# Two-layer graph attention on one core: the first layer's byte mask multiplied after the float16 split instead of before it

**Profiler page.** One profiled execution on the slowest core, in us unless ns is written; L12 is line 12 of the kernel. 1 busy time (PEld: TensorE's weight loads), 2 busy tenths in 40 slices (PEclk: granted clock), 3 DMA queues, 4 the chain that ended last, 5 costly groups with the idle time before them and its releaser, 6 DMA issues.

```text
span 3092.3 us, 96415 instructions
## 1 busy us (share of the span) xinstructions
PE 2927.6 (95%) x40717; PEld 2517.0 (81%) x40717; DVE 2730.3 (88%) x2726; ACT 1507.2 (49%) x2278; POOL 512.6 (17%) x460
## 2 busy tenths in 40 slices
PE   3999999999999999999959999999999999999994
PEld 3766777666677666677659999999999999999994
DVE  5899889999988999988979999989899998989992
ACT  6777777777777777777743020302112030210204
POOL 7033222333312333312210000000000000000000
PEclk7999999999999999999979999999999999999997
DMA  8867778877777878677222222323222223322220
GB/s 133 105 93 97 96 100 103 100 107 103 101 95 98 103 106 105 100 95 99 59 77 48 62 55 62 69 56 69 52 72 55 55 69 62 69 48 56 54 49 7
DMA packets 601363, 243.10 MB, mean 79 GB/s; under 512 B 545296, under 2 KB 562192, under 8 KB 601120
## 3 DMA queue, kind: packets, MB, share of 16 engines
q0 software_dynamic: 41376, 92.41, 25.8%
q1 hardware_dynamic: 538496, 138.71, 22.3%
q10 hardware_dynamic: 21248, 8.40, 1.4%
HBM read 293.87 MB, written 79.83 MB: 121 GB/s over the span
## 4 chain that ended last, share of the span: by engine, by line
PE 75%; DVE 15%; issue 3%; ACT 3%; POOL 2%; DMA 1%; SPq 0%; DVEq 0%; ACTq 0%; POOLq 0%
PE acc L1108 46%; PE acc L1093 14%; PE acc L1079 13%; DVE ep_sb L839 7%; DVE ep_sb L849 6%; ACT ep_sb L642 1%; PE aux L1169 1%; PE aux L1148 1%; DMA m_sb<-mask_scratch 1%; DVE oc L859 1%; PE aux L1158 1%; DVE es L798 0%; DMA mask_scratch<-in_adj_dram 0%; POOL v L441 0%; POOL rstd L431 0%
## 5 line engine op out<-in xcount | busy, mean ns | idle before, releaser
L1108 PE MATMUL acc<-v,ep_sb 128*128 (+1 forms) x24576 | 1417.0, 220 | 14.2 <-issue 14.2
L1108 PEld LDWEIGHTS acc<-v,ep_sb 128*128 128x128 f16 x24576 | 1414.6, 98 | 14.9 <-issue 14.6
L963 DVE SCALAR_TENSOR_TENSOR ep_sb<-v_raw,xT_hi,m_sb 128x1024 f32<-128x1024 f32 x1024 | 1257.7, 1281 | 101.4 <-PE acc L1108 97.0
L1093 PEld LDWEIGHTS acc<-v_raw,ep_sb 128*128 128x128 f16 x12288 | 737.6, 98 | 192.9 <-issue 61.9
L1093 PE MATMUL acc<-v_raw,ep_sb 128*128 128x129 f16 (+1 forms) x12288 | 794.1, 220 | 39.3 <-DVE ep_sb L839 39.1
L849 DVE TENSOR_TENSOR ep_sb<-ep_sb,m_sb 128x1024 f32<-128x1024 f32 x512 | 672.2, 1313 | 128.7 <-ACT ep_sb L642 126.0
L642 ACT ACTIVATE ep_sb<-acc,beta_n,beta_s 128x1024 f32<-128x1024 f32 x512 | 617.4, 1206 | 251.8 <-PE acc L1079 222.8
L839 DVE TENSOR_TENSOR ep_sb<-ep_sb 128x1024 f16<-128x1024 f32 x512 | 661.8, 1293 | 0.0
L650 ACT CAST ep_sb<-ep_sb 128x1024 f16<-128x1024 f32 x512 | 530.7, 1036 | 72.9 <-DVE ep_sb L849 67.9
L1079 PE MATMUL acc<-xT_hi,xT_lo 128*128 128x512 f16 x1024 | 388.4, 379 | 0.0
L1079 PE MATMUL acc<-xT_lo,xT_hi 128*128 128x512 f16 x1024 | 388.3, 379 | 0.0
(11 more groups left out here) (134 smaller groups left out, 1210.0 us busy)
## 6 DMA issues: line engine op xcount, KB each, us to landing
mask_scratch<-in_adj_dram POOLq DMA_DIRECT2D x64, 1024.0 KB, 15.5
v_raw<-weight_scratch POOLq DMA_DIRECT2D x8, 1024.0 KB, 7.2
v<-in_x_dram SPq DMA_DIRECT2D x8, 512.0 KB, 6.4
m_sb<-mask_scratch SPq DMA_TRANSPOSE x256, 4.2
xb<-in_x_dram ACTq DMA_DIRECT2D x16, 256.0 KB, 7.4
x_scratch<-xb POOLq DMA_DIRECT2D x16, 256.0 KB, 2.7
h_scratch<-hb POOLq DMA_DIRECT2D x16, 256.0 KB, 3.9
xT_hi<-h_scratch POOLq DMA_DIRECT2D x8, 512.0 KB, 5.2
```

The source lines that it names most:

```text
L963: ins = dve.scalar_tensor_tensor(out=p1[:, u, k, :], in0=w_pair[b % 2][:, k, :], scalar=c_pair[:, k, ds(jt, 1)], in1=mask_at(q, u), op0=AL ...
L1093: ins = pe.matmul(acc0(t), tile_columns(p_16[:, r, wh, s * BLK:(s + 1) * BLK], t), v0[:, ds((q * UNR + u) * (2 * VP) + vh * VP, VW)], star ...
L1108: ins = pe.matmul(acc1(i), p1_half[:, u, k, t * P:(t + 1) * P, 1 - wh], v1_16[:, ds(jt * 2 * HW + (2 * k + vh) * VP, VW)], start=(first an ...
```

**Starting point.**

| what | value |
|---|---|
| median of three runs | 3093.86 us (3093.01 to 3093.89) |
| the profiled execution, its time and its span | 3094.16 us, 3092.3 us |
| busy: PE, PEld, DVE, ACT, POOL | 95%, 81%, 88%, 49%, 17% of the span |
| chain that ended last, by engine | PE 75%, DVE 15%, issue 3%, ACT 3% |
| granted TensorE clock, 300 to 1500 us | 1.00 |
| mask products (L849) that ran from 600 to 1000 us | 143, so one pair in 400 / 143 = 2.80 us |
| TensorE's waits for the subtraction (L839) ahead of values (L1093) | 39.1 us |
| first layer's last pairs end | about 1550 us into the span |

**Reference program.**

```python
def _L0_gnn_ref(x, adj, beta):
    norm2 = jnp.linalg.norm(x, axis=1, keepdims=True)
    cos = beta * (x @ x.T) / (norm2 @ norm2.T + EPS)
    masked = cos + (1.0 - adj) * NEG
    P = jax.nn.softmax(masked, axis=1)
    return P @ x

def _L1_gnn_ref(x, adj, ff0_w, ff1_w, attn_w, g1, b1, g2, b2):
    ...
    for i in range(K):                                   # K = 2 heads
        h = x_norm @ ff0_w[i].T
        e = jax.nn.leaky_relu((h @ attn_w[i, :c])[:, None] + (h @ attn_w[i, c:])[None, :])
        atten = jax.nn.softmax(jnp.where(mask, e, jnp.float32(NEG)), axis=1)
        att = _ln(atten @ h + x, g2, b2)
        h_next = h_next + jax.nn.elu(att @ ff1_w[i].T) / K
    return h_next

h = jnp.maximum(_layernorm(x, axis=-1), 0.0)
x = x + _L0_gnn_ref(h, adj, L0_gnn_beta)
h = jnp.maximum(_layernorm(x, axis=-1), 0.0)
x = x + _L1_gnn_ref(h, adj, ...)
```

**Modification.** After the exponential ScalarE rounds the unmasked value to the high float16 half (it no longer waits for VectorE), VectorE subtracts to get the unmasked low half, and multiplies by the mask last. The two halves of a weight now lie side by side in one 32-bit word, and the mask product runs in place on these words, read as float32, so one product masks both halves. VectorE's order becomes subtraction of p, then mask product of p-1. The scale of the weights, PSC, goes from 4096 to 16384. A buffer of exponentials comes free after the subtraction, a buffer of mask bytes is taken as free after the last product. TensorE reads the weights from the words, with a step of 8 bytes between columns of a tile where it was 4 bytes. The order of calls in ScalarE's and TensorE's turns is not touched.

```diff
-PSC = 4096.0
+PSC = 16384.0
...
-        p_16 = ep_sb[:, EBUF * 2 * BLK:].bitcast(F16).rearrange("p (r h n) -> p r h n", r=PRING, h=2)
+        p_words = ep_sb[:, EBUF * 2 * BLK:].rearrange("p (r n) -> p r n", r=PRING)
+        p_half = ep_sb[:, EBUF * 2 * BLK:].bitcast(F16).rearrange("p (r n h) -> p r h n", r=PRING, h=2)
...
                 if q >= MBUF:
-                    sp.wait_ge(pw_made, (q - MBUF + 1) * PAIRS)
+                    sp.wait_ge(p_made, (q - MBUF + 1) * PAIRS)
                 load_mask(0, q)
...
                 act.wait_ge(scores_done, pair + 1)
                 if not fresh:
-                    act.wait_ge(p_made, pair - EBUF + 1)
+                    act.wait_ge(plo_made, pair - EBUF + 1)
                 act.activation(e_sb[:, r, :].rearrange("p (s n) -> p s n", s=2), acc[:, 2 * (r % 2):2 * (r % 2) + 2, :],
                                ACT.Exp, bias=beta_n[:, 0:1], scale=beta_s[:, 0:1]).then_inc(exp_done, 1)
 
             def high_weights(pair, r, fresh):
 
-                act.wait_ge(pw_made, pair + 1)
+                act.wait_ge(exp_done, pair + 1)
                 if not fresh:
                     act.wait_ge(pv_done, 2 * (pair - PRING) + 2)
-                act.copy(p_16[:, r, 0, :], e_sb[:, r, :]).then_inc(phi_made, 1)
+                act.copy(p_half[:, r, 1, :], e_sb[:, r, :]).then_inc(phi_made, 1)
...
             def low_weights(pair, r):
 
                 dve.wait_ge(phi_made, pair + 1)
-                dve.tensor_tensor(p_16[:, r % PRING, 1, :], e_sb[:, r % EBUF, :], p_16[:, r % PRING, 0, :],
-                                  ALU.subtract).then_inc(p_made, 1)
+                dve.tensor_tensor(p_half[:, r, 0, :], e_sb[:, r, :], p_half[:, r, 1, :], ALU.subtract)\
+                    .then_inc(plo_made, 1)
+
+            def masked(pair, q, r):
+
+                dve.wait_ge(plo_made, pair + 1)
+                words = p_words[:, r, :].rearrange("p (s n) -> p s n", s=2)
+                dve.tensor_tensor(words, words, mask_pair(q, r), ALU.mult).then_inc(p_made, 1)
 
             def turn0(b, q, first=False):
                 for r in range(PAIRS):
                     pair = b * (NT // 2) + q * PAIRS + r
-                    e = e_sb[:, r, :].rearrange("p (s n) -> p s n", s=2)
-                    dve.wait_ge(exp_done, pair + 1)
-                    if r == 0:
+                    low_weights(pair, r)
+                    if r == 1:
                         dve.wait_ge(mask_in, (b * NQ + q + 1) * 16)
-                    dve.tensor_tensor(e, e, mask_pair(q, r), ALU.mult).then_inc(pw_made, 1)
-                    if not (first and r == 0):
-                        low_weights(pair - 1, r - 1)
+                    if r:
+                        masked(pair - 1, q, r - 1)
+                    elif not first:
+                        masked(pair - 1, q + NQ - 1, PAIRS - 1)
...
-                            ins = pe.matmul(acc0(t), tile_columns(p_16[:, r, wh, s * BLK:(s + 1) * BLK], t),
+                            ins = pe.matmul(acc0(t), tile_columns(p_half[:, r, 1 - wh, s * BLK:(s + 1) * BLK], t),
                                             v0[:, ds((q * UNR + u) * (2 * VP) + vh * VP, VW)],
                                             start=(first and t % 2 == 0 and i == 0), stop=(last and i == 2),
```

More of the change, by code:

```diff
@@ L256, in adj_prenorm_two_layers @@
         exp_done = sem("exp_done")
-        pw_made, phi_made = sem("pw_made"), sem("phi_made")
+        phi_made, plo_made = sem("phi_made"), sem("plo_made")
         p_made = sem("p_made")
@@ L372, in _ @@
                     sp.wait_ge(mask_in, (b * NQ + q) * 16)
-                    sp.wait_ge(pw_made, (b * NQ + q - MBUF + 1) * PAIRS)
+                    sp.wait_ge(p_made, (b * NQ + q - MBUF + 1) * PAIRS)
                     load_mask(b, q)
@@ L378, in _ @@
                 if q < MBUF:
-                    sp.wait_ge(pw_made, (NB * NQ + q - MBUF + 1) * PAIRS)
+                    sp.wait_ge(p_made, (NB * NQ + q - MBUF + 1) * PAIRS)
                 else:
@@ L886, in _ @@
                         stats_h1(b)
-            low_weights(S1 // 2 - 1, UNR // 2 - 1)
+            masked(S1 // 2 - 1, NQ - 1, PAIRS - 1)
             no_keys0(NB)
```

**Predicted.** It took a dependence ring over two pairs to bound the first layer: at most 4.04 us per pair, 3.95 taken, so 512 x (3.95 - 2.80) = +589 us, about 3683. Predicted 3685 us, range 3580 to 3800.

**Outcome.** Run time went up by 26.2%.

The changed kernel takes 3899.61 us (median, 3885.66 to 3927.04), where the kernel before took 3093.88 us: a ratio of 1.262 with a 95% interval of 1.258 to 1.265, or 806 us more. The time is above the top of the predicted range.

The account below looks back on a forecast made before the run.

Parts of the forecast that it names:

- a ring over two pairs: First layer: values of p wait for scores of p+2, scores of p+4 for values of p; 8.1 us per two pairs.
- TensorE bounds the first layer before: First layer, kernel before: TensorE is packed, six score matmuls 1.29 us and 24 value matmuls 1.38 us.
- nothing of the second layer changes: Second layer: its instructions are unchanged, so the whole +589 us falls in the first layer.
- half of the gap at a turn of the loop: TensorE, first layer: about 0.9 us more at each turn of four pairs, of which 0.46 counted per two pairs.
- TensorE's clock: First layer: a lower granted clock during the new stalls could add more; no size given.
- The rounding in the ring: ScalarE's cast to float16, between exponential and subtraction: adds about 0.95 us to the two pairs.
- the two VectorE passes: VectorE's subtraction and mask product, after the cast: 2.6 us less their overlap, before values of p.
- the statistics passes of VectorE: VectorE between turns, now on the ring: could add 20 to 40 us.
- The pace before: First layer, kernel before: 2.80 us per pair from the profile's table, subtracted from the forecast 3.95.

**Why the prediction was right in direction and short in size.**

The main cause of the slowdown is the order of work. The changed kernel takes 3899.6 us instead of 3093.9 because the values of a pair now wait for VectorE's mask product, which stands behind the subtraction of the next pair, which waits for ScalarE's rounding of that pair, which stands behind the exponential, and so the scores, of the pair after. So the values of pair p hang on the scores of p+2, and the scores of p+4 come behind the values of p on TensorE: a ring over two pairs closes. Before, the values of p hung on the scores of p+1, the ring spanned three pairs and was shorter in time, and TensorE's own pace hid it. With the mask product alone moved next to its own subtraction, the kernel took 3203.3 us: 696 of the 806 us came back with no pass, no word and no byte changed. Everything else of the change (the two halves in one word, the new scale, TensorE's 8-byte step) was still in it and cost no more than the 109 us that this kernel takes over before. From the other side, the kernel before with nothing but its subtraction one pair later took 3404.1 us, ratio 1.100.

- **That TensorE bounds the first layer before, and nothing of the second layer changes:** right. TensorE waited 39 us in all for the subtraction before; in the changed kernel it waits 588 us for the mask product.
- **That a ring over two pairs forms:** right, and visible as one. The forecast was at most 8.1 us for two pairs, with half of the gap at a turn of the loop in it. While the clock did not fall, a turn of four pairs took 16.28 us in the mean, so 8.14 us for two. The same reasoning put the ring of the kernel before with its subtraction one pair later at 6.5 us, and its trace shows 6.54.
- **The step that failed: TensorE's clock.** The forecast had only a clause on it ("could add more") and no term in the sum, though its own ring leaves TensorE idle by a third. In the changed kernel the granted clock averages 0.91 in the first layer, where it was 1.00; score matmuls start every 0.43 us instead of 0.215 for about 400 us. With filler matmuls in TensorE's waits the clock stayed at 1.00 and the time fell by 172 us, to 3727.7 us, with 3968 matmuls more. The changed kernel's own turns say about the same: the 34 of 127 in which the clock did not fall took 16.28 us, all of them 17.76 us in the mean, which is 190 us over the layer. The clock matters here since TensorE's work is a link of the ring, 2.7 of its 8.2 us: a slower link lengthens the ring, even though TensorE has idle time. At the full clock, at 3727.7 us, the forecast of 3685 us would have been 1.2% short. The Trainium skill, "TensorE: Matmul & The Clock Gate", Part 1, says that the clock gate follows how busy the array has recently been, and that its setting is either half or full. The trace agrees on the two settings: of the 2563 score matmuls that start within 0.7 us of the one before, 2038 start 0.21 to 0.22 us and 465 start 0.42 to 0.43 us after it.
- **The rounding in the ring: mis-sized.** From the end of the exponential to its end it was put at about 0.95 us, by its old duration of 1.03. Writing every second float16 of a word it takes 1.34 us, and ends 1.25 us after the exponential. That is 0.30 us more in a ring of two pairs, 0.15 per pair. From there to the end of the mask product, the two VectorE passes took 2.56 us in the mean, where 2.6 less their overlap was forecast, so they add little or nothing (means over the pairs during which the clock did not fall). The pace at the full clock was 4.09 us per pair (a block of 32 pairs in 130.9 us, with the fillers) where 3.95 was forecast: 0.14 x 512 = 72 us. That figure holds the statistics passes of VectorE too, for which the forecast allowed 20 to 40 us outside its sum and which no run sets apart.
- **The pace before: mis-read.** 2.80 us per pair came from counting mask products in ten stretches of 40 us, where one that crosses a border counts twice. The forecast's own rows, 4 x 2.67 us and 0.93 us at each turn, give 2.90. A block of 32 pairs takes 91.9 us, 2.87 us per pair, which takes 0.07 x 512 = 36 us off the loss.

Together: 589 forecast, plus 172 for the clock, plus 72, less 36, is 797 of the 806 us. That the last two terms have opposite signs and half cancel is luck.

What stays open is the last 109 us that the kernel with its mask product moved still takes over before. Its two passes keep VectorE busy for 2.74 us per pair, where it was 2.50 before, which speaks for VectorE as the limit; its GpSimd was no slower than before (500.5 us busy, 512.6 before) and its VectorE waited only 2.3 us in all for mask bytes. With the halves in one word alone, in the old order, the kernel took 3207 and 3255 us, 113 and 161 us over before; there GpSimd was slower, masks came late, and the clock fell to 0.95 in the first layer. Which instruction's 4-byte step does this was not tried.

**What to carry to other kernels.**

In a software pipeline over several engines, write down for each engine which pair it handles in which order, and follow a tile through: each place where an engine takes a neighbour's work first ties the tile to a later one. The sum of the links divided by the number of pairs that the ring spans is the floor of the pace; it was about 6.5/3 us here, an estimate, below TensorE's 2.67 and so hidden, and became 8.1/2, with the same amount of work. And where a ring leaves TensorE waiting, price the granted clock as a term of its own, since TensorE's matmuls are links of the ring.

**What the runs showed of the hardware.**

- TensorE busy for 1653 of 2230 us (74%), with 80 waits of up to 2.3 us for the mask product between 600 and 1100 us, had a mean granted clock of 0.91 and no idle time of TensorE longer than 2.6 us; with the old kernel's subtraction one pair late it was busy for 1451 of 1740 us (83%) and had 1.00. More work on TensorE, 3968 filler matmuls in its waits, made the changed kernel faster, by 172 us.
- ScalarE's rounding of 128x1024 from float32 to float16 took 1.04 us into packed halves and 1.34 us into every second half of the words.
- TensorE's value matmuls took 1.38 us for 24 with the weights' columns 4 bytes apart as well as 8 bytes apart. A weight load took 98 ns in the one case and 114 to 118 ns in the other, beside the matmuls.
- One small operation of GpSimd (a power of 128x4 elements) took 1.04 us in the changed kernel, where no VectorE instruction ran beside it. It took 1.9 us beside VectorE's passes on packed halves in the kernel before, and a median of 6.8 us, up to 9.3, beside those on interleaved halves in the old order, where the longest lay across seven VectorE passes. With the mask product next to its own subtraction it took at most 2.1 us beside passes on the same interleaved halves, so the step of the halves alone does not decide it. The Trainium skill, "GPSIMD Engine Reference", in its table of specifications, says that GpSimd's ways into SBUF are shared with VectorE and contended when VectorE reads two inputs from SBUF. The traces agree in that this work slows beside such passes.
